# First pass over the experts: order of the operand halves, and when the second pass's gathers start

### Which function is being tuned?

```python
def reference(x, ...):
    x = x + _L0_attn_ref(_L0_cond_ref(x, ...), ...)
    x = x + _L0_ffn_ref(_L0_cond2_ref(x, itok_B_0_8, ...), ...)
    return x

def _dispatch_compute(xf, top_expert, w1, w2, capacity):    # in _L0_ffn_ref, for each of the 2 choices
    tok_idx = indices[jnp.minimum(pos, tokens - 1)]
    xe = jnp.where(valid[..., None], xf[tok_idx], 0.0)
    h = jax.nn.gelu(jnp.einsum('ech,ehf->ecf', xe, w1), approximate=True)
    ye = jnp.einsum('ecf,efh->ech', h, w2)
    ...
```

### What does the change do?

It has four parts. The gathers of the first pass read their indices from the table itself, without a copy to `take` first. VectorE makes the low halves of the first two operands before the sums, and the other low halves between the sums, with T2 formed second and T3 third. The gathers of the second pass wait until the first pass's last operand has been turned. In the light slots at the end of the attention, the halves of `x1t` come behind those of `kv` on ScalarE and on VectorE.

```diff
+    def first_gathers(self, pool, tokens):
+        table = self.slot_sb[:].rearrange("p q k e w -> p (q k e w)")
+        size = 4 * EXPERTS
+        for q in range(G):
+            pool.indirect_dma_start(out=self.xg[:, q, :], out_offset=None, in_=tokens,
+                                    in_offset=bass.IndirectOffsetOnAxis(table[:, size * q:size * q + 1], 0)).then_inc(self.x_in[q].sem, 16)
+
     def gathers(self, pool, tokens, p, e, k):
         pool.tensor_copy(self.take[:, k, :], self.column(e, k, 0)).then_inc(self.take_done.sem, 1)
-        wait(pool, self.take_done, p, 1)
+        wait(pool, self.take_done, p)
...
-        if Bb:
+        def x1_hi_half():
             wait(act, x1_tr, Bb[0], Bb[1] + 1)
             act.activation(x1t[:, :, 0, :], four(bank[5][:]), ACT.Copy).then_inc(x1_hi.sem, 1)
+
+        if Bb and heavy:
+            x1_hi_half()
         if A:
...
+        if Bb and not heavy:
+            x1_hi_half()
...
-        if Bb:
+        def x1_lo_half():
             link(x1_hi, Bb)
             dve.tensor_tensor(x1t[:, :, 1, :], four(bank[5][:]), x1t[:, :, 0, :], ALU.subtract).then_inc(x1_lo.sem, 1)
+
+        if Bb and heavy:
+            x1_lo_half()
         if A:
...
+        if Bb and not heavy:
+            x1_lo_half()
...
-        start.gathers(pool, tokens, 0, 0, 0)
+        start.first_gathers(pool, tokens)
...
+    def one_sum(dve, p, n, a, b):
+
+        for block in (a, b):
+            if block in (B11, B21, B12, B22):
+                block_gathered(dve, p, block)
+            else:
+                wait(dve, x_sums, p, block - T1 + 1)
+        dve.tensor_tensor(x_block(n), x_block(a), x_block(b), ALU.subtract).then_inc(x_sums.sem, 1)
+
...
         if which in (T1, T2, T3, T4):
-            wait(act, x_sums, p, {T1: 1, T3: 2, T2: 3, T4: 4}[which])
+            wait(act, x_sums, p, which - T1 + 1 if is_first(p) else {T1: 1, T3: 2, T2: 3, T4: 4}[which])
...
     def gathers(pool, p, e, k):
         wait(pool, x_lo, p - 1, 7)
+        if isinstance(p, int) and p == 1:
+            wait(pool, xs_in[6], 0, 1)
         start.gathers(pool, tokens, p, e, k)
...
     def vector_program(dve):
-        x_first_sums(dve, 0)
-        x_second_sums(dve, 0)
-        for n in range(7):
+        for n in (0, 1):
             x_lo_half(dve, 0, 0, n)
+        one_sum(dve, 0, T1, B12, B11)
+        one_sum(dve, 0, T2, B22, T1)
+        x_lo_half(dve, 0, 0, 2)
+        x_lo_half(dve, 0, 0, 3)
+        x_lo_half(dve, 0, 0, 4)
+        one_sum(dve, 0, T3, B22, B12)
+        one_sum(dve, 0, T4, B21, T2)
+        x_lo_half(dve, 0, 0, 5)
+        x_lo_half(dve, 0, 0, 6)
         run(dve, vector_pass)
```

### What did one profiled run look like?

The page is one execution under the profiler, slowest core; times in us unless marked ns, Lnnn a source line. Parts: engine busy times, 40 slices in busy tenths (PEclk is TensorE's granted clock), DMA queues, the critical chain, the costliest instruction groups (busy, mean ns, idle before and its releaser), DMA issues.

```text
span 2921.8 us, 50918 instructions
## 1 busy us (share of the span) xinstructions
PE 2787.9 (95%) x19924; PEld 1615.3 (55%) x19924; DVE 1906.6 (65%) x4225; ACT 1197.5 (41%) x2324; POOL 855.3 (29%) x918
## 2 busy tenths in 40 slices
PE   6999999986999999999997599999999999999997
PEld 3444444432555555555554366666666666666665
DVE  6666666664556657666657676777676767666763
ACT  6454444542433323333322444444444444444441
POOL 2555554443125334334434111111101111111100
PEclk9999999998999999999998699999999999999999
DMA  4000110001423223223223544534443444344431
GB/s 175 30 26 33 44 44 30 15 28 58 174 75 115 82 78 116 81 84 98 91 70 109 127 98 106 109 101 108 88 115 86 114 99 109 91 103 102 100 67 15
DMA packets 190686, 247.78 MB, mean 85 GB/s; under 512 B 132304, under 2 KB 133152, under 8 KB 185712
## 3 DMA queue, kind: packets, MB, share of 16 engines
q1 hardware_dynamic: 154512, 153.99, 18.0%
q0 software_dynamic: 26720, 73.76, 10.7%
q10 hardware_dynamic: 9216, 16.78, 1.5%
HBM read 175.24 MB, written 42.34 MB: 74 GB/s over the span
## 4 chain that ended last, share of the span: by engine, by line
PE 68%; DVE 3%; issue 1%; DMA 1%; ACT 1%; POOL 0%; SPq 0%; DVEq 0%; ACTq 0%; POOLq 0%
PE a_bank L88 24%; PE e_bank L2153 20%; PE e_bank L2107 19%; PE a_bank L1528 1%; PE a_bank L1497 1%; PE a_bank L1513 1%; DVE s_w L1120 1%; DVE e_ys L2251 1%; PE a_bank L1542 1%; PE a_bank L1567 0%; PE a_bank L1279 0%; PE a_bank L1574 0%; DMA e_xs<-e_x_rows 0%; ACT s_w L1106 0%; DVE s_w L1306 0%
## 5 line engine op out<-in xcount | busy, mean ns | idle before, releaser
L2153 PE MATMUL e_bank<-s_w,e_hh 128*128 128x512 f16 x3072 | 725.4, 379 | 1.7 <-DVE e_ys L2251 1.3
L2107 PE MATMUL e_bank<-e_xs,s_w 128*128 128x256 f16 x5376 | 655.6, 274 | 39.4 <-DMA e_xs<-e_x_rows 34.1
L2107 PEld LDWEIGHTS e_bank<-e_xs,s_w 128*128 128x128 f16 x5376 | 527.3, 98 | 187.7 <-DMA e_xs<-e_x_rows 35.7
L2153 PEld LDWEIGHTS e_bank<-s_w,e_hh 128*128 128x128 f16 x3072 | 299.9, 98 | 285.0 <-DVE e_ys L2251 3.3
L88 PE MATMUL a_bank<-s_w 128*128 128x512 f16 x1536 | 341.6, 379 | 0.4 <-DVE s_w_sum_area L1699 0.4
L1141 POOL COPY s_take<-s_slot_sb 128x4 int32<-128x4 int32 x16 | 3.9, 243 | 868.1 <-DVE e_x_rows L2089 865.0
L88 PEld LDWEIGHTS a_bank<-s_w 128*128 128x128 f16 x1536 | 145.4, 97 | 167.8 <-issue 0.9
L2239 DVE CAST e_hh<-e_hf 128x512 f16<-128x512 f32 x256 | 108.6, 424 | 152.8 <-ACT e_hf L2207 89.1
L929 POOL TENSOR_TENSOR c_acc<-c_acc,c_lagged 128x448 f32<-128x448 f32 (+6 forms) x224 | 178.5, 797 | 61.3 <-DVE c_lagged L817 40.5
L2241 DVE TENSOR_TENSOR e_hh<-e_hf,e_hh 128x512 f16<-128x512 f32 x256 | 177.3, 692 | 8.8
L88 PE MATMUL a_bank<-s_stage,s_w 128*128 128x512 f16 x768 | 176.1, 379 | 0.0
(11 more groups left out here) (279 smaller groups left out, 4641.7 us busy)
## 6 DMA issues: line engine op xcount, KB each, us to landing
s_stage<-in_experts_dram SPq DMA_DIRECT2D x128, 512.0 KB, 4.4
c_xt_in<-in_x_t_dram SPq DMA_DIRECT2D x8, 1024.0 KB, 7.7
c_x_in<-in_x_dram SPq DMA_DIRECT2D x8, 1024.0 KB, 4.9
cond_t<-c_prod_h SPq DMA_DIRECT2D x8, 1024.0 KB, 3.9
s_w<-cond_t SPq DMA_DIRECT2D x32, 256.0 KB, 4.1
a_xr<-in_x_dram SPq DMA_DIRECT2D x32, 256.0 KB, 3.6
out_dram<-a_xo ACTq DMA_DIRECT2D x32, 256.0 KB, 2.0
tokens<-a_y ACTq DMA_DIRECT2D x32, 256.0 KB, 2.0
```

Of the source, the lines that this page charges most:

```text
L2107: last = pe.matmul(out, w1[:, j, a, c, w, :], xs[:, k, b, x, c, :], start=(start and n == 0), stop=(n == 5), skip_group_check=not start)
L2153: last = pe.matmul(bank[4 + q][:], hh[:, f % 4, a, q * P:q * P + P], w2[:, f, w, :], start=(f == 0 and i == 0), stop=(f == FC - 1 and i == 2))
```

### How long did it take before?

| | before |
|---|---|
| time, median of 3 runs | 2921.8 us (2921.14 to 2924.53) |
| profiled execution, own time | 2923.6 us |
| its span from first to last instruction | 2921.8 us |
| mean granted TensorE clock | 0.980 |
| PE busy | 2787.9 us, 95% |
| DVE busy | 1906.6 us, 65% |
| ACT busy | 1197.5 us, 41% |
| POOL busy | 855.3 us, 29% |
| PE L2107 (first layer of the experts) | 655.6 us busy, 39.4 us idle before it, 34.1 of that released by the turned operands (DMA e_xs<-e_x_rows) |
| share of PE in the chain that ended last | 68% |

### What was predicted before the run?

TensorE, idle until the first pass's operands are turned, bounds the remaining 1.27 ms. Landing 11.7 us earlier, plus 0.6 (index copy) and about 1 (drain), less 1 to 2 (last gather), sums to about 11.8: 2910.0 us, range 2905.5 to 2915.0.

### Faster or slower?

New time over old: 0.9967, so close to no change.

| | before | changed |
|---|---|---|
| time, median | 2922.85 us (6 runs, 2921.14 to 2928.04) | 2913.9 us (6 runs, 2911.22 to 2918.35) |
| ratio to the kernel before | 1 | 0.9967, 95% interval 0.9955 to 0.9979 |
| span of the profiled execution | 2921.8 us | 2911.6 us |
| first product of the second weight pair, first pass | 1650.49 us | 1641.32 us |

What follows compares the result with a forecast made beforehand.

Steps and rivals of the forecast that it cites:

- the last turn's landing: First pass's seventh operand turn: starts near 1633.4 us and lands near 1636.7, 11.7 us ahead of 1648.42.
- the shares: Two delays before the first expert pass: second pass's gathers slowing the last turns about 7 us, and SyncE's late issues.
- holding the second pass's gathers: Second pass's gathers, begun just ahead of the last turn: held back, they leave the last turns about 7 us shorter.
- the early issues: SyncE's turns in the first pass: 1 and 2 out by 1622 to 1623 us, not after 1629.17; third about 1628.
- TensorE's work shifts whole behind the last turn: TensorE's dependent work behind the last turn was expected to shift whole with the earlier landing, 11.7 us.
- The index copy: Start of the first pass's gathers: dropping the copy of their indices is worth some 0.6 us.
- the drain: End of the attention: kv's halves ahead of x1t's gain about 1 us.
- the last gather beside the early turns: First pass's last gather, landing 6.33 us after issue: two early turns running beside it may hold it back 1 to 2 us.
- the way to the slower side: Early turns delay the last gathers 7 us for each of the two; last turn lands near 1650.7, kernel about 2924 us.

### Why was the prediction right, and which of its steps were not?

The prediction was 2910.0 us (2905.5 to 2915.0), faster with a chance of 0.90. The measured 2913.9 us, 0.9967 of before with an interval of 0.9955 to 0.9979, lies inside the range. The gain was about 9 us where 11.8 us were forecast; what is missing is mostly the 2.6 us that TensorE's work behind the last turn lost again (below).

**The main cause.** TensorE's first expert pass starts earlier because the last of its seven operands is turned, that is transposed by its DMA, 11.8 us sooner (landed at 1636.6 in place of 1648.42 us), and most of that comes from VectorE's new order. Low halves that are ready while VectorE waits for the last gather go ahead of the sums, so SyncE issues its first turn at 1620.93 in place of 1629.17 us. With this order alone, neither gathers held nor drain changed, the kernel took 2914.8 us in place of 2922.4 us, and the time from the first sum to the second weight pair fell from 24.57 to 16.29 us: 8.28 of the 9.12 us that the whole change gains there. The last turn is then issued some 4.6 us sooner after the first sum, and lands in 4.5 us in place of 10.3 us.

**Right: the last turn's landing.** Forecast for about 1636.7 us, 11.7 us earlier; measured 1636.6 us, 11.8 us earlier. The first sum stands at the same time in both traces by coincidence (see the sum of the two traces below), but the forecast does not hang on that: it puts the landing 10.8 us behind the first sum, and 10.7 us were measured.

**Wrong in size: the shares.** The prediction gave 7 us of these 11.7 us to holding the second pass's gathers and the rest to the early issues, as if the two added up. They remove one and the same collision. The gathers started at 1634.08 us and met the last two turns, which took 10.3 us to land. With the gathers held and nothing else changed, every turn landed within 3.4 us, and the time fell by 4.4 us. But with the turns issued early and the gathers not held, the last one took 4.5 us, since most were done when the gathers came: of the 7 us that the hold was to give, the new order alone gives 5.8 us. Alone, the hold moved the second pair by 5.45 us; on top of the new order it moved it, together with the drain and the index, by 0.84 us, 0.62 us of which is a faster clock in one product. The Trainium skill's page "DMA: Bandwidth & Descriptors", section "Queues, rings and completion order", says that each DMA engine goes round between the queues that have work, a packet at a time. The traces agree as far as they go: turns and gathers sit on different queues, and a turn beside gathers took up to 10.3 us, one without them 3.4 us.

**Wrong: TensorE's work shifts whole behind the last turn.** It did not: the second pair started 2.1 us after the last turn's landing before and 4.7 us after it with the change, so 2.6 us went back. The last product of the first pair needs c22, an addition on VectorE that has to read TensorE's running sum first. In VectorE's program c22 stands behind the first hidden chunk's halves and behind low halves of the third weight pair, which wait in turn for ScalarE's high halves. Before, the late turn covered this queue; now the product waits 3.29 us for c22. With these weights prepared while both engines waited for the gathers, and c22 put first, the product started 0.4 us after the last turn, and the second pair 2.89 us earlier against the first sum.

**Small terms: the index copy mis-sized, the drain not settled.** The index copy was to give 0.6 us and the drain 1 us. The two alone took 2923.0 us against 2922.4 us, ratio 1.0001 (0.9991 to 1.0011), which allows a gain of up to 2.6 us, so the traces have to tell. From the landing of the routing table to the first gather it was 0.86 us with the copy (1614.26 to 1615.12) and 0.79 us without it (1613.34 to 1614.13): the copy is worth 0.07 us, as 0.73 us in which GpSimd waits for nothing that the profile shows have come in its place. The drain's new order brought VectorE's attention outputs forward by 1.13 us (6.15 to 5.02 us behind the first light slot's addition), but a later cast took 1.13 us longer (last section); 0.9 us of the gain were left where the last projection starts and 0.3 to 0.45 us at its end, compared at about like lengths of it. That these misses did not show in the forecast is luck: the 1.6 us of the two terms were nearly cancelled by the 1 to 2 us set against them for the last gather.

**Open: the last gather beside the early turns.** That gather was forecast to land 1 to 2 us later, or, in the way to the slower side, 7 us for each of the two turns. From the first gather's start to T1 it was 10.80 us before and 11.74 us with the whole change, 0.94 us more; with the new order alone it was 10.55 us, no later at all. The two early turns were slow beside the gathers, 6.0 and 5.4 us to land with the whole change, but the third could not be issued before 1628.01 us, when both had landed, so that cost nothing. Why the gathers' delay shows only in the two kernels that have both the early turns and the indices from the table (11.78 us in the other) stays open; with the indices from the table and late turns it was 10.81 us.

**The sum of the two traces.** The addition in the first light slot of the drain came 1.85 us later in the trace of the changed kernel, behind stages that the change does not touch. From there to T1, the first sum, it was 1.90 us shorter, mostly TensorE's clock in one projection; T1 to second pair 9.12 us shorter, 0.62 us of it the clock in the last product of the first pair; the rest 1.03 us shorter. Together 10.20 us, the difference of the spans, 2921.8 and 2911.6 us.

### What carries over to other kernels?

In a stage that fills a pipeline, look for engines that stand idle with inputs at hand while they wait for later ones in program order, and let the work that feeds the longest queue (here seven turns at 1.35 us an issue) go first. Two remedies for one collision don't add: ask of each what is left of its gain with the other in place. When a late transfer goes, look in the same trace at what its consumer waits for next on another engine, since work that was put there to fill the wait becomes the wait.

### What did the runs show of the hardware?

A cast on VectorE of 128 x 128 numbers, in the first light slot of the attention's drain, took 0.22 us in the three traces with the old drain, and 1.33 to 1.35 us in the three with the new one. The timelines of VectorE and GpSimd in the changed kernel:

```profile
1579.70 1.35 DVE L1767 CAST a_ht<-a_hf 128x128 f16<-128x128 f32 x1
```

```profile
1579.69 1.27 POOL L1898 TENSOR_TENSOR a_xo<-a_xr,a_bias_rows 128x512 f32<-128x512 f32 x1
```

The cast started just as GpSimd's addition did, and ended 0.09 us after it (1581.05 and 1580.96 us). Before, it started at 1578.98 us, near the end of that addition (1577.81 to 1579.07), and took 0.22 us. The new drain moved the cast against GpSimd's work by about a microsecond, into its way. The same cast in the next slot of the changed kernel shows a smaller overlap: it started 0.90 us after that slot's addition, took 0.49 us and ended 0.1 us behind it.

```profile
1593.05 1.29 POOL L1898 TENSOR_TENSOR a_xo<-a_xr,a_bias_rows 128x512 f32<-128x512 f32 x1
...
1593.95 0.49 DVE L1767 CAST a_ht<-a_hf 128x128 f16<-128x128 f32 x1
```

In the kernel with the third weight pair prepared early, that slot's addition (1592.86 to 1594.12 us) was over when the cast came (1595.13 us), and it took 0.22 us. The Trainium skill's page "SBUF — State Buffer", section "Who interferes with whom", says that VectorE and GpSimd share a pair of ports, that a cast can take it, and that the engine that comes second stands still until the other's instruction ends. These times agree with it.

Between the first and the second light slot's additions, where TensorE waits again and again, its granted clock was 0.82 to 0.90 in five traces and 1.00 in the sixth. Whether the last projection of the attention ran at full clock (5.35 us) or partly at the lower level (7.2 to 7.6 us) went with none of the edits. A single trace can so show 2 us for or against a change that is worth 0.4 us.
